# Attention with top-k: score units of the long blocks over seven of eight steps in place of six

## The diff under test

One constant goes from 24 to 28. It is the number of slots over which the units of a block of 16 or 24 are dealt out, and, divided by four, the number of steps that have slots. Blocks of 8 units keep their 16 slots. The three engine programs and the store queue follow the same table.

```diff
-UNITS = 24
+UNITS = 28
```

## The computation

```python
q, k = l2norm(q), l2norm(k)                       # k, v: 4 memory keys in front
dots = einsum('bhid,bhjd->bhij', q, k) * QK_SCALE
dots = einsum('hg,bgij->bhij', W_pre_th, dots)    # heads are mixed
dots = where(causal, mask_value, dots)
vk = top_k(dots, 64)[0][..., -1:]
dots = where(dots < vk, mask_value, dots)
attn = softmax(dots)
attn = einsum('hg,bgij->bhij', W_post_th, attn)   # and mixed again
out = einsum('bhij,bhjd->bhid', attn, v) * head_scale_params
```

## Baseline

| quantity | value |
|---|---|
| profiled execution, time / span | 3578.9 / 3576.6 us |
| PE busy | 3147.3 us (88%) |
| VectorE (DVE) busy | 2548.2 us (71%) |
| ScalarE (ACT) busy | 2522.9 us (71%) |
| GpSimd (POOL) busy | 2020.7 us (56%) |
| unit products, L989 and L990 | 880 each, mean 529 ns each |
| unit copies, L1355 | 440, mean 854 ns |
| score stores of 343 KB | 3.4 us from issue to landing (median) |

### Profiler output for the unedited kernel

One profiled execution on the slowest core, in us unless ns is written; L12 is line 12 of the kernel. 1 busy time (PEld: TensorE's weight loads), 2 busy tenths in 40 slices (PEclk: granted clock), 3 DMA queues, 4 the chain that ended last, 5 costly groups with the idle time before them and its releaser, 6 DMA issues. The chain is left out here.

```text
span 3576.6 us, 73640 instructions
## 1 busy us (share of the span) xinstructions
PE 3147.3 (88%) x23206; PEld 2081.0 (58%) x23206; DVE 2548.2 (71%) x6406; ACT 2522.9 (71%) x5857; POOL 2020.7 (56%) x6011
## 2 busy tenths in 40 slices
PE   7999999996788998888899887899888888987998
PEld 4444444443566666755666665566676566666566
DVE  4444444434788998678999867899986889985354
ACT  3444444443788989688999967899986888995222
POOL 1221221222787767687776767776767877674332
PEclk9999999997899999989999989999997999999999
DMA  3222222225466664355666345566534556641010
GB/s 129 95 89 106 106 104 96 83 82 171 142 175 175 182 188 99 101 154 169 181 188 167 93 115 158 177 185 190 141 88 131 172 173 182 183 106 49 31 36 30
DMA packets 363531, 467.11 MB, mean 131 GB/s; under 512 B 29476, under 2 KB 295204, under 8 KB 362664
## 3 DMA queue, kind: packets, MB, share of 16 engines
q1 hardware_dynamic: 363048, 461.62, 43.8%
HBM read 227.18 MB, written 234.36 MB: 129 GB/s over the span
## 5 line engine op out<-in xcount | busy, mean ns | idle before, releaser
L1125 ACT ACTIVATE junk<-D,nt 128x76 int8<-128x76 f32 (+62 forms) x1440 | 1070.5, 747 | 96.7 <-POOL nt L1213 63.6
L1030 PE MATMUL banks<-kr,E 128*128 128x128 f32 (+1 forms) x4672 | 702.4, 299 | 115.9 <-ACT AT L1148 65.9
L1030 PEld LDWEIGHTS banks<-kr,E 128*128 128x128 f32 (+1 forms) x4672 | 602.3, 202 | 264.3 <-issue 156.0
L1003 PE MATMUL banks<-Sg,kpre 128*128 128x109 f32 (+51 forms) x1568 | 601.7, 492 | 23.3 <-POOL maskb L1282 13.1
L1355 DVE COPY Sn<-banks 128x686 f32<-128x686 f32 (+11 forms) x440 | 375.9, 854 | 167.9 <-PE banks L990 134.2
L1380 DVE SCALAR_TENSOR_TENSOR W<-SG,sgn,W 128x76 f32<-128x76 int8 (+14 forms) x480 | 412.7, 899 | 107.1 <-POOL W L1235 106.6
L989 PE MATMUL banks<-kT,qT 64*128 64x343 f32 (+11 forms) x880 | 393.1, 529 | 102.6 <-DVE Sn L1355 95.8
L1148 ACT ACTIVATE AT<-banks 128x512 f32<-128x512 f32 (+3 forms) x768 | 344.8, 479 | 187.0 <-PE banks L1030 186.2
L1058 PE MATMUL banks<-AT,V 128*64 128x64 f32 x9216 | 391.8, 233 | 82.1 <-issue 72.5
L1058 PEld LDWEIGHTS banks<-AT,V 128*64 128x64 f32 x9216 | 322.6, 142 | 156.6 <-issue 139.6
L1445 DVE SCALAR_TENSOR_TENSOR E<-D,vk,E 128x12 f32<-128x12 f32 (+56 forms) x512 | 394.5, 779 | 3.1 <-ACT E L1135 1.5
(11 more groups left out here) (197 smaller groups left out, 5250.7 us busy)
## 6 DMA issues: line engine op xcount, KB each, us to landing
score_scratch<-Sn SPq DMA_DIRECT2D x96, 343.0 KB, 3.4
v_scratch<-a_share SPq DMA_DIRECT2D x32, 512.0 KB, 3.6
q_scratch<-a_share SPq DMA_DIRECT2D x32, 512.0 KB, 2.8
k_scratch<-a_share SPq DMA_DIRECT2D x32, 512.0 KB, 2.8
gate_scratch<-a_share SPq DMA_DIRECT2D x32, 512.0 KB, 2.7
kT<-k_scratch SPq DMA_DIRECT2D x32, 512.0 KB, 5.1
gateT<-gate_scratch SPq DMA_DIRECT2D x32, 512.0 KB, 10.0
qT<-q_scratch SPq DMA_DIRECT2D x31, 512.0 KB, 6.6
```

Source lines behind the costliest of these rows:

```text
L1003: out = nc.tensor.matmul(bank[:, 0:c], kpre[:].rearrange("p h r -> p (h r)"), Sg[:, g % 3, c0:c1], start=True, stop=not diagonal)
L1030: out = nc.tensor.matmul(ps[5 + i % 2][0:rows, c % 4 * P:(c % 4 + 1) * P], E[:, g % 4, c * P:c * P + rows], kr[:, g % 4, :], start=True, s ...
L1125: nc.scalar.activation(out, D[:, e, 1:1 + n], ACT.Sign, bias=nt[:, r, e:e + 1], scale=-1.0, accum_out=cnt[:, r, e:e + 1]).then_inc(s[f"cnt ...
```

## Timing with the edit

The kernel now needs 3.0% more time.

The changed kernel takes 3684.79 us (median of four runs, 3677.67 to 3689.0) against 3577.68 us (the three runs on record and one taken beside these): slower by 3.0%, ratio 1.0297 with an interval of 1.0277 to 1.0318. The work is the same, 73,640 instructions in both.

The account below looks back on a forecast made before the run. No single engine was taken to set the pace. Per block, 3.0 us gained against about 3.2 lost was worth nearly nothing; a net 0.9 us stall in 20 blocks added 18 us: 3596 us, within 3555 to 3635.

Parts of the forecast that it names:

- the wait that was forecast: TensorE's mix waits for the next block's first score load: 1 to 2 us, net 0.9 in 20 blocks, 18 us.
- moving the units is worth nearly nothing by itself: Attention stage, per block: smoothing the units gains 3.0 us in early steps and lengthens step six by about 3.2 us.
- 3.0 us gained in the early steps: Per block with 24 units: 1.3 us for step five, 0.9 for step one, 0.8 for steps 0 and 3 together.
- 3.2 lost in step six: Step six, already full on VectorE and ScalarE at 9.30 us, grows about 3.2 us from four more copies.
- The sum: End of step six to mix: unit 0.9, copy 0.9, store 4.0, load 4.2, 10.0 us against 10.5 available.
- one or two for semaphores and issue: Estimated 1 to 2 us for hand-overs, on top of 10.0 us from last unit to first load's landing.
- The keys and queries there: Said to queue behind the held first load of the next block's scores; no size given.

## Review

### Why the prediction was wrong

**The direction held, but not by the wait that was forecast.** That the last store would hold the first load was right; what TensorE then waited for was not this load. 3596 us was forecast, within 3555 to 3635, and 3684.79 us measured. The main cause is the load queue. Its first load of the next block's scores waits for the last score store, and since that store has moved to step six of a block's eight steps, everything behind the load goes out late: the value rows (the block's rows of V) stand last there, and the value product of the next block's step 0 starts 11.2 us into that step where it started 5.8 us into it. Step 0 grew by 127.1 us over the 20 boundaries behind blocks that make 16 or 24 units (pieces of the next block's scores). With the queue held in this way and no unit moved, the kernel took 3692.04 us; the changed kernel took 3684.79.

**That moving the units is worth nearly nothing by itself held in steps 1 to 7.** The estimate was 3.0 us gained in the early steps and 3.2 lost in step six, per block. The traces show 3.7 us gained in steps 1 to 5 (74.8 over 20 blocks), 3.1 lost in step six and 0.3 gained in step seven. Step 0 can't be split between the two effects.

**The failed step: the stall was sized at the first load alone.** The sum was set up from the last unit through its copy, store and load to the first mix (TensorE's product over the heads, on the scores loaded back): 10.0 us plus one or two for semaphores and issue, against 10.5 us of time. In the trace this chain took 6.9 to 11.2 us, 8.7 in the mean; the hand-overs in it took 0.2 to 0.7 us and not one or two. The stall of 1 to 2 us in each block, 0.9 net, did not come: the first mix waited at five of the 20 boundaries, 0.2 to 1.4 us, 4.1 us in all. So the term that turned the forecast to slower hardly occurred, and that the direction came out is luck as far as it goes. The net loss was 5.4 us per block (108.65 over 20), with 6.4 in step 0, and it came from what stands behind the load. The keys and queries there were named in one sentence without a price, and the value rows, behind two more tiles of scores, not at all.

**What stood in its place.** Keys, queries, two tiles of scores and the value rows, some 2.3 MB, used to be issued over 9 us, spread through steps six and seven; now they go out in 5 us (at one boundary looked at closely 1882.3 to 1887.1 us, 1828.5 to 1837.9 before). There the value rows were issued 4.6 us later as counted from the end of step 7 (1.8 us before it in place of 6.4), and their last packet came 13.2 us after the issue in place of 10.8. The two make the delay of 7 us. The value rows are also slow in themselves: their 512 KB took 7.7 us from first packet to last, with 3 to 4 packets in flight, where the megabyte of keys and queries ahead had passed in 5.7 us with 13. The Trainium skill, "DMA: Bandwidth & Descriptors", section "Queues, rings and completion order", says that on each DMA engine the descriptors of one issuing engine are taken in the order of the ring. The trace agrees: the second tile, issued behind keys and queries, took 9.4 us to land where the first, 4 KB smaller, took 4.1; its first packet started 4.6 us after its issue, when 1,857 of the 2,048 packets of keys and queries had ended.

**The row that would have told.** TensorE already stood 72.5 us before the value product in the kernel before, put down to "issue", that is, to nothing that the profile shows. In the 20 steps at hand it stood 0.3 to 4.2 us there, and at all 20 boundaries the last packet of the value rows ended 0.6 to 0.9 us before the product began. A load that is already the last to arrive has no slack: 7.2 of the 7.8 us by which step 0 grew at the boundary above are the later start of this product. With the value rows loaded three steps earlier under the same change, the growth of step 0 fell from 127.1 to 20.5 us and the time to 3630.40 us, though the mix still waited 61.1 us for scores. With the keys early as well and the queries behind the second tile, step 0 was 23.1 us shorter than before the change, and the time 3611.99 us.

**TensorE's clock added a part.** At the same boundary TensorE waited 0.87 and 3.14 us around one 1.58 us product, and 3.17 us more before the value product. That product then ran at a granted clock of 0.50, the lower of the two levels, where it had been 1.00: its 48 products took 2.83 us and not 1.62. The Trainium skill, "TensorE: Matmul & The Clock Gate", section "Part 1: The HAM clock gate", says that the clock has two levels, 1.2 and 2.4 GHz, and falls when the engine has been idle. The trace agrees: its records have 0.5 and 1.0 alone, and here the fall is a consequence of the late loads. Nothing hides it behind the value rows: over the 20 boundaries this first part of the value product took 48.0 us where it had taken 33.7, some 14 of the 127.1 us.

**What stays open.** No run has the units over seven steps with the bunch dispersed and the stores undisturbed, since every load moved ahead of the stores cost some 60 to 90 us elsewhere. Whether the 18.4 us gained in steps 1 to 7 can be kept is not shown. No run moves the value rows in another shape, with more packets in flight.

### What to carry to other kernels

When work is moved later, follow not only the transfer that depends on it but every transfer behind it in the same queue, down to the last one that somebody waits for; price the bunch by the time that the loads ahead take and the load itself takes, not by the median landing of one load. Bytes alone don't give that time: look at how many packets of each load are in flight. Before that, look for waits that the profile can't name: if the packets of a load end just before such a wait does, each time, that load has no slack. And a load is not free for being early: ahead of stores that have two buffers it stops the engine that fills them.

### What the runs showed of the hardware

I had not expected that 512 KB of value rows put ahead of the score stores would cost more than the wait they remove. Step four grew by 83.3 us over the 20 blocks, with waits of VectorE for its store buffers of 88.7 us in all in place of 5.4, and up to 6.2 us at a time, although the DMA engines' share of busy time in one such step was only 0.52. The packets tell what that share hides. The value rows went 3 to 4 packets at a time, in the kernel before and after the change and wherever they were put, and took 6 to 10 us from first packet to last; and a score store issued behind them landed only after their last packet, in each of the 20 blocks. In the last 5.9 us before such a last packet (1914.50 to 1920.40 us) the DMA engines' share was 0.41.
